# Node ticks moved behind each pass of six edge groups, and slot numbers copied by ScalarE, in a graph-convolution and mixture-of-experts kernel

### Which function is being tuned?

```python
# feats: x, 6250 nodes x 256; 200,000 edges src -> dst, sorted by dst
h = feats * rsqrt(deg_out)[:, None]
m = segment_sum(h[src], dst) * rsqrt(deg_in)[:, None]
x1 = m @ W_gc + b_gc + (feats @ W_res + b_res)
logits = x1 @ Wg + bg; vals, idx = top_k(logits, 2); gates = softmax(vals)
# 64 experts: rows of x1 are sorted by expert; each expert (256 -> 512 -> 256)
h1 = gelu(x1[tok] @ w1[e] + b1[e]); y_e = h1 @ w2[e] + b2[e]
y = x1 + scatter_add(gates * y_e)
y = (y - mean) * rsqrt(var + 1e-5) * gamma + beta      # over nodes
out = layernorm(feats + y)
```

### What was edited?

The ticks of a pass no longer stand behind their groups. Behind the sixth group of a pass each of DVE, PE and ACT runs one loop (`ticks_of_step`) from field 2 of the pass's first group to field 3 of its last, with one tick in its body. In pass 32 they stay behind every group. In the expert stage the two copies of slot numbers move from POOL to ACT: `gather_slots(e + 2)` at the head of ACT's expert e, behind a wait for the gathers of e, and `scatter_slots(e)` at its end, behind the Gelu chunks and a wait for the scatters of e - 2. POOL waits for the semaphores `slot_copied` and `row_copied` as before. ACT's expert loop now has two experts to an iteration. The Exp of the gates comes behind the first two slot copies.

```diff
@@ -311,6 +311,19 @@
                                                  skip_runtime_bounds_check_because="the branch holds it above zero"))
                 tick(i, behind)
 
+        def ticks_of_step(eng, it, tick):
+            before = field(eng, group_code(eng, it * RING), 2)
+            now = field(eng, group_code(eng, it * RING + (RING - 1)), 3)
+            with eng.If(now > before):
+                with eng.Fori(before, now) as t:
+                    t = a_tile(t)
+
+                    def behind(k, stage):
+                        with eng.If(t > k - 1):
+                            stage(nc.s_assert_within(t - k, 0, NT - 1 - k,
+                                                     skip_runtime_bounds_check_because="the branch holds it above zero"))
+                    tick(t, behind)
+
         def last_ticks(eng, tick):
             i = field(eng, group_code(eng, GROUPS - 1), 3)
             with eng.If(i < NT):
@@ -486,8 +499,6 @@
 
                 if not first:
                     pool.wait_ge(tokens_t, e - 1)
-                    start()
-                pool.tensor_copy(slot_idx[:, par, 0, :], gidx[:, bass.ds(e * SLOTCH, MAIN)]).then_inc(slot_copied, 1)
                 pool.wait_ge(slot_copied, e + 1)
                 start()
                 for k in range(MAIN):
@@ -496,14 +507,8 @@
                         in_offset=bass.IndirectOffsetOnAxis(ap=slot_idx[:, par, 0, k:k + 1], axis=0),
                         bounds_check=last_node, oob_is_err=False).then_inc(gathered[par][k], 16)
 
-            def store_slots(e, par, first):
-                if not first:
-                    for k in range(MAIN):
-                        pool.wait_ge(scattered[par][k], prior_scatter(e, par))
-                    start()
-                pool.tensor_copy(slot_idx[:, par, 1, :], sidx[:, bass.ds(e * SLOTCH, MAIN)]).then_inc(row_copied, 1)
+            def store_slots(e, par):
                 pool.wait_ge(row_copied, e + 1)
-                start()
                 for k in range(MAIN):
                     pool.wait_ge(out_ready, e * MAIN + (k + 1))
                     start()
@@ -546,7 +551,7 @@
                 extra_chunks(e, chunks_of(e))
                 if ahead:
                     load_slots(e + 2, par, False)
-                store_slots(e, par, first)
+                store_slots(e, par)
 
             load_slots(0, 0, True)
             load_slots(1, 1, True)
@@ -648,22 +653,33 @@
                 for q in range(RING):
                     ahead = q + LEAD
                     indices(it + ahead // RING, ahead % RING, first and ahead < RING)
-                    ticks_of_group(act, group_code(act, it * RING + q), tick)
+                ticks_of_step(act, it, tick)
             step(0, True)
             with act.Fori(1, STEPS - 1) as it:
                 step(it, False)
-            it = STEPS - 1
             for q in range(LASTQ):
-                ticks_of_group(act, group_code(act, it * RING + q), tick)
+                ticks_of_group(act, group_code(act, (STEPS - 1) * RING + q), tick)
             last_ticks(act, tick)
 
 
-            act.wait_ge(gap_ready, 1)
-            act.activation(gate[:, :, 1], gate[:, :, 1], ACT.Exp).then_inc(exp_ready, 1)
             nextra = act.alloc_register("act_nextra")
             act.reg_mov(nextra, 0)
 
-            def expert(e, first):
+            def gather_slots(e, par, first):
+                if not first:
+                    for k in range(MAIN):
+                        act.wait_ge(gathered[par][k], nth(e, par) * 16)
+                act.activation(slot_idx[:, par, 0, :], gidx[:, bass.ds(e * SLOTCH, MAIN)], ACT.Copy).then_inc(slot_copied, 1)
+
+            def scatter_slots(e, par, first):
+                if not first:
+                    for k in range(MAIN):
+                        act.wait_ge(scattered[par][k], prior_scatter(e, par))
+                act.activation(slot_idx[:, par, 1, :], sidx[:, bass.ds(e * SLOTCH, MAIN)], ACT.Copy).then_inc(row_copied, 1)
+
+            def expert(e, par, first, ahead=True):
+                if ahead:
+                    gather_slots(e + 2, par, False)
                 act.drain()
                 act.activation(b1e[:, :], b1T[:, :, bass.ds(e, 1)], ACT.Copy)
                 act.drain()
@@ -684,7 +700,7 @@
                     last.then_inc(h1_ready[k], 1)
                 for k in range(MAIN):
                     act.wait_ge(l1_done[k], e + 1)
-                    if not first:
+                    if not (isinstance(e, int) and e == 0):
                         act.wait_ge(l2_done[k], e)
                     if k == 0:
                         hidden(k)
@@ -694,9 +710,20 @@
                             hidden(k)
                         with act.Else():
                             act.sem_inc(h1_ready[k], 1)
-            expert(0, True)
-            with act.Fori(1, EX) as e:
-                expert(e, False)
+                scatter_slots(e, par, first)
+            act.wait_ge(slots_ready, 1)
+            gather_slots(0, 0, True)
+            gather_slots(1, 1, True)
+            act.wait_ge(gap_ready, 1)
+            act.activation(gate[:, :, 1], gate[:, :, 1], ACT.Exp).then_inc(exp_ready, 1)
+            act.wait_ge(tables_done, 1)
+            expert(0, 0, True)
+            expert(1, 1, True)
+            with act.Fori(1, EX // 2 - 1) as i:
+                expert(i * 2, 0, False)
+                expert(i * 2 + 1, 1, False)
+            expert(EX - 2, 0, False, False)
+            expert(EX - 1, 1, False, False)
 
             for g in range(NB):
                 act.wait_ge(centered, g + 1)
@@ -970,7 +997,10 @@
                     dve.wait_ge(group_mm, g + 1)
                     dve.tensor_tensor(acc[:, bass.ds(first_tile, 1), :], acc[:, bass.ds(first_tile, 1), :],
                                       banks[q % 2][:, 0:D + 1], ALU.add).then_inc(acc_added, 1)
-                    ticks_of_group(dve, c, tick)
+                    if final:
+                        ticks_of_group(dve, c, tick)
+                if not final:
+                    ticks_of_step(dve, it, tick)
             step(0, True)
             with dve.Fori(1, STEPS - 1) as it:
                 step(it, False)
@@ -1253,7 +1283,10 @@
                             n = pe.snap(extra, min_val=1, max_val=GROUPS * NT)
                             pe.wait_ge(hotx_ready, n)
                             multiply(banks[2], hotx, q, groupx_mm)
-                    ticks_of_group(pe, c, tick)
+                    if final:
+                        ticks_of_group(pe, c, tick)
+                if not final:
+                    ticks_of_step(pe, it, tick)
             step(0, True)
             with pe.Fori(1, STEPS - 1) as it:
                 step(it, False)
```

### What does the profiler show before the change?

The page is one execution under the profiler, slowest core; times in us unless marked ns, Lnnn a source line. Parts: engine busy times, 40 slices in busy tenths (PEclk is TensorE's granted clock), DMA queues, the critical chain, the costliest instruction groups (busy, mean ns, idle before and its releaser), DMA issues.

```text
span 3165.5 us, 45195 instructions
## 1 busy us (share of the span) xinstructions
PE 2121.1 (67%) x10262; PEld 1744.6 (55%) x10263; DVE 1253.0 (40%) x3095; ACT 395.2 (12%) x1350; POOL 2068.9 (65%) x2118
## 2 busy tenths in 40 slices
PE   7955556555566666666767677777758887889460
PEld 6944444444444455555555555555547776878350
DVE  9961111122223233334444445555522122222367
ACT  0010000000000000000101111111112222222113
POOL 2017777777777777777777777777546566666703
PEclk6557777778788778888888889999969898999775
DMA  8033333333333333333333333333234354555332
GB/s 276 0 105 101 102 100 102 101 102 103 102 103 104 102 105 104 104 105 104 105 105 105 106 104 107 107 106 107 75 120 152 126 169 152 165 159 169 118 116 81
DMA packets 205309, 362.59 MB, mean 115 GB/s; under 512 B 43336, under 2 KB 126070, under 8 KB 205054
## 3 DMA queue, kind: packets, MB, share of 16 engines
q0 software_dynamic: 93888, 230.63, 25.0%
q1 hardware_dynamic: 104058, 123.31, 12.2%
q10 hardware_dynamic: 7108, 6.43, 0.6%
HBM read 328.57 MB, written 57.52 MB: 122 GB/s over the span
## 4 chain that ended last, share of the span: by engine, by line
POOL 51%; issue 23%; PE 13%; DVE 6%; DMA 3%; POOLq 2%; DVEq 2%; PEld 1%; ACT 0%; SPq 0%; ACTq 0%; PEldq 0%
POOL ring L467 23%; POOL stage L467 22%; POOL ring L494 4%; PE bank L1282 3%; PE bank L1288 3%; PE bank L1153 3%; POOL y L510 2%; PE bank L1173 2%; DMA ring<-nodes,slot_idx 1%; DVE acc L1066 1%; DMA stage<-y 1%; DVE stage L775 1%; POOLq L543 1%; PE bank L1213 1%; PE bank L1275 1%
## 5 line engine op out<-in xcount | busy, mean ns | idle before, releaser
L467 POOL DMA_INDIRECT ring<-table,ring_idx x792 | 796.7, 1006 | 241.9 <-issue 240.3
L467 POOL DMA_INDIRECT stage<-table,ring_idx x776 | 780.9, 1006 | 236.3 <-issue 235.2
L1173 PE MATMUL bank<-ring,hot 128*128 128x257 f32 x1056 | 312.8, 461 | 176.1 <-DMA ring<-table,ring_idx 163.4
L1173 PE MATMUL bank<-stage 128*128 128x257 f32 x1040 | 305.0, 457 | 169.6 <-DMA stage<-table,ring_idx 162.7
L1173 PEld LDWEIGHTS bank<-ring,hot 128*128 128x128 f32 x1056 | 243.0, 236 | 239.6 <-issue 165.5
L1173 PEld LDWEIGHTS bank<-stage 128*128 128x128 f32 x1040 | 237.4, 234 | 232.1 <-issue 159.3
L971 DVE TENSOR_TENSOR acc<-acc,bank 128x257 f32 x196 | 83.0, 423 | 619.3 <-PE bank L1173 581.7
L510 POOL DMA_INDIRECT y<-ring,slot_idx x192 | 192.0, 1000 | 115.8 <-issue 86.0
L494 POOL DMA_INDIRECT ring<-nodes,slot_idx x192 | 197.7, 1030 | 96.5 <-POOL slot_idx L490 55.2
L1282 PEld LDWEIGHTS bank<-ring,stage 128*128 128x128 f32 x1984 | 241.8, 199 | 12.3 <-issue 6.6
L1173 PE MATMUL bank<-ring,stage 128*128 128x257 f32 x528 | 171.2, 495 | 115.2 <-DMA ring<-table,ring_idx 79.0
(11 more groups left out here) (233 smaller groups left out, 2601.9 us busy)
## 6 DMA issues: line engine op xcount, KB each, us to landing
stage<-in_L_gnn_w_dram SPq DMA_DIRECT2D x128, 512.0 KB, 4.0
ring<-table,ring_idx POOLq DMA_INDIRECT x792
y<-zeros SPq DMA_DIRECT2D x49, 256.0 KB, 2.7
stage<-y SPq DMA_DIRECT2D x14, 896.0 KB, 7.3
stage<-table,ring_idx POOLq DMA_INDIRECT x776
stage<-in_L_gnn_b_dram SPq DMA_DIRECT2D x64, 128.0 KB
nodes<-yS ACTq DMA_DIRECT2D x49, 128.0 KB
xs<-in_x_dram SPq DMA_DIRECT2D x1, 6144.0 KB
```

What stands on the lines that cost most here:

```text
L467: pool.indirect_dma_start(out=ring(q)[:, j, 0:D], out_offset=None, in_=table[:, :], in_offset=bass.IndirectOffsetOnAxis(ap=ring_idx[:, q, ...
L1173: last = pe.matmul(bank[:, 0:D + 1], hots[:, j, :], ring(q)[:, j, :], start=j == 0, stop=j == CPG - 1)
```

### How fast was the old version?

| what | us |
|---|---|
| median of 3 runs | 3174.9 (3174.74 to 3176.61) |
| the profiled execution | 3167.29 |
| its span, first to last instruction | 3165.5 |
| gather stage, first L467 to the sum of group 195 | 217.7 to 2279.9 |
| expert stage, first gather to last scatter | 2309.4 to 2971.8 |

### Faster or slower?

The edit saved 2.3% of the run time.

The changed kernel takes 3098.7 us (median of 8 runs, 3092.5 to 3105.5) against 3172.1 for the kernel before (8 runs, 3168.6 to 3176.6): ratio 0.9769, 95% interval 0.9755 to 0.9782, 73 us less. Forecast were 3126 and a gain of 49 us, in a range of 3096 to 3160: inside it, with the gain a third too small.

The account below looks back on a forecast made before the run. POOL was taken to bound the gather stage until 2107 and the expert stage, PE and DVE the stretch between. Saving 75 and losing 26 gave -49: 3118 against the profiled 3167.3, 3126 against the median; range 3096 to 3160.

Parts of the forecast that it names:

- POOL's turn: Expert stage: without two copies and waits a turn takes 7.9 us instead of 9.61; saving 75 us, between 45 and 106.
- PE's lower clock: Expert stage: PE's 477 us of work becomes 530 at 0.90 of the clock; if 20 more show, the saving is 45.
- Cover for ACT's copies: Expert stage: two copies of some 0.2 us an expert fit beside ACT's 450.8 us of idle time.
- Rival 3: Expert stage: the copies' wait moves to ACT instead of going; with no gain 3201 us; chance 0.09.
- Gather stage until 2107: Gather stage: POOL sets the pace, a DMA every 1.31 us, so shedding branches on other engines changes 0.
- Late ticks: End of gather stage: put off ticks lie beside nothing; group 195 summed at 2305.2 instead of 2279.5, 26 us later.
- A burst of three: End of gather stage: three ticks in a row take 30 us, ends 27 and 36; then 1.8 to the next sum.
- A pass without ticks: Passes 30 and 31: sums 9.2 and 3.5 us apart in turn, then 0.7 from the last sum to the clamp.
- The jumps: Tick loops: a jump back was taken at the short loop's price, at most 0.15 us, instead of the long loop's 3.3.
- Rival 4: Tick loops: their jumps cost as much as the long loop's; 3153 us; chance 0.10.
- rival 1: End of gather stage: late ticks cost under 10 us because bursts overlap better than period 9.0; 3105 us; chance 0.15.
- Rival 2: Expert stage: gain only 45 us or less, as uneven experts, lower clock and gather flight come up; 3161 us; chance 0.14.

Follow-up runs that it names:

- ticks_only: The kernel before with only the first part (ticks in one loop per pass, POOL's copies as before): 3190.8 us, ratio 1.0072.
- gather_copy_only: The changed kernel, but POOL copies the target rows itself again; only the copy ahead of the gathers stays on ACT: 3149.6 us, ratio 0.9938.
- two_transfers: The changed kernel with two of the three gathers and scatters of each expert, part of the result left out: 3063.3 us, ratio 0.9661.

### Why was the prediction right, and where it was not?

**POOL's turn.** Forecast 7.9 us, measured 7.92. Of the saving, 75 was forecast and 82 measured. The turn sets the stage at 8.85 and 8.7 us (620 and 614 us against 615 and 608 from the turns), and at 7.92 PE is level with it; without a third of the DMAs 546 remain. I leaned too far toward PE's lower clock: granted is 0.95 in the stage now, against 0.90, with PE's wait for gathered rows down from 92.8 to 39.7 us.

**Cover for ACT's copies.** Held. POOL waited 5.1 us in all ahead of its gathers for their row numbers, and 3.3 us for target rows. Rival 3 is out: the waits were removed, not moved.

**Gather stage until 2107.** POOL did not wait for a late sum or late row numbers, as forecast: L480's idle time is 0.30 us issue throughout. But the term of 0 was wrong. The median of the 1568 gathers is 8 ns shorter, 12 us in all. The forecast took the duration of an unchanged instruction as given. This is the step that failed; the second part of the change brings it.

**Late ticks.** Forecast 26 us later at group 195; the first part alone gives 28.0 (2307.5 against 2279.5) and, between the changed kernel and the copies alone, 24.6 (2295.1 against 2270.5). Two sizes in it were off against each other. A burst of three with the step to the next sum was put at 31.8 us; the three in the changed kernel took 35.3, 32.0 and 31.7, for a DVE gap of 0.5 us ahead of the second and third clamp and ticks that often met the lower clock (granted 0.84 from 2176 to 2208, the burst of pass 30, against 1.00 from 2144 to 2176). A pass without ticks was put at 35.3 and took 32.5: groups stand 8.25 and 2.86 us apart where 9.2 and 3.5 were taken, against a clamp 2.0 behind the last sum instead of 0.7. Net in the changed kernel the shift is only 16, as the stretch began earlier: group 179 is summed at 2106.3 instead of 2115.1, and its clamp stands at 2108.3 instead of 2115.7, 7.4 us earlier.

**The jumps.** The short price was right: within a burst DVE has 0.51 to 0.54 us of issue ahead of a clamp, and at the end of pass 29 0.68 us ahead of L886, where 3.27 stood:

```profile
2140.99 0.16 DVE L981 RECIPROCAL rs<-tmp  x1
2141.84 0.23 DVE L886 TENSOR_SCALAR dstq<-dstT,neg_base 128x8 f32 x1 [0.68 <-issue]
```

The Trainium skill (Runtime: NRT & Kernel Launch, Instruction fetch mechanics) says that a taken branch must fetch its target first where that lies outside the current window of instruction pages. These runs agree: with long loops 1.95 MB of code were fetched and DVE idled 3.2 to 3.5 us at the jumps back behind passes 29 and 30, with short ones 0.18 MB and 0.7 us. Rival 4 is out, and rival 1 too, as late ticks do cost. Rival 2 is out: the saving passed 75.

**The sum.** -75 + 26 = -49 was forecast. The trace has -82 + 28 - 12 = -66, and the timed runs -73, as the profiled execution before lies 5 us below its median and the one after 3 above. Of the 17 us between forecast and trace the gathers make 12, the expert stage 7 more, and the late ticks take 2 back. Split by the copies alone, the part ahead of the expert stage is -9.0 for the gathers and +24.6 for the ticks, the same sum. The range held the result because it was drawn wide: 3098.7 is below the 3110 to 3145 given for this mechanism and nearest to rival 1's 3105, whose mechanism the runs exclude. The time alone would have spoken for the wrong account.

### What carries over to other kernels?

Work that is off the path while another engine feeds the stage is not off it at the stage's end: putting it off to the end of a pass costs as much there as the engines must then do beside nothing, and it pays to keep it in place for as many passes as a lag needs to be worked off (ten were enough here, three too few; nothing between was tried). Where an engine that issues DMAs back to back sets the pace, small work beside them is worth moving to an idle engine: here two copies and the waits for them took 1.7 of 9.6 us. And a change with two parts is best timed part by part: here one lost 0.7% and the other gained 2.9%.

### What was not expected of the hardware?

An indirect gather of 128 rows takes POOL 1.006 us (median of 1568) in the three kernels in which POOL copies the three int32 columns ahead of the scatters (before, ticks_only, gather_copy_only), and 0.998 us in the nine others profiled, in which ACT does, although no such copy has run by then. Whether it is the copy's presence in POOL's program or its absence from ACT's is not shown. The expert stage's scatters split the same way and with the opposite sign, median 0.992 us in the three and 1.002 in eight of the nine (1.006 in two_transfers). Its gathers hardly differ between the kernel before and the changed one, 1.022 and 1.023. In the gather stage the difference holds from the first stretch to the last, by the medians of either ring half, and is worth 12 us of POOL's time in this kernel.
